# Attention's projections: rotation buffers in turn, a second norm's factor from the first norm's moments, leading semaphore values raised by ScalarE

## The diff under test

A second norm (`ln_1`) takes the moments of X from the first (`ln_0`) and makes its factor as (var * (1 + EPS) + EPS^2)^-0.5, so UN is made from X at once; the `again` rounds go. XB is made after the split of the last block. `side` and `turnedqk` get a second copy each, in the tile `hT[1]`, used by turns; the split's first and second subtraction are issued apart (`take_first`, `take_second`) with the next block's rotation between, and the copies have a semaphore each. The norms, cosine products and memsets of GpSimd stand in another order. ScalarE raises the leading values in place of GpSimd, in both stages.

```diff
-    def __init__(self, st, name):
-        self.stats = st.sb(name + "_stats", [P, NT, 6])
-        self.mv = st.sb(name + "_mv", [P, NT, 2])
+    def __init__(self, st, name, of=None):
+        self.again = of is not None
+        self.stats = of.stats if of else st.sb(name + "_stats", [P, NT, 6])
+        self.mv = of.mv if of else st.sb(name + "_mv", [P, NT, 2])
         self.ve = st.sb(name + "_ve", [P, NT])
         self.rs = st.sb(name + "_rs", [P, NT])
         self.negmean = st.sb(name + "_negmean", [P, NT])
         self.shift = st.sb(name + "_shift", [P, NT])
-        self.stats_done = st.sem(name + "_stats_done")
-        self.mean_var_ready = st.sem(name + "_mean_var_ready")
+        self.stats_done = of.stats_done if of else st.sem(name + "_stats_done")
+        self.mean_var_ready = of.mean_var_ready if of else st.sem(name + "_mean_var_ready")
         self.var_eps_ready = st.sem(name + "_var_eps_ready")
         self.rstd_ready = st.sem(name + "_rstd_ready")
         self.shift_ready = st.sem(name + "_shift_ready")
...
 
     c = slice(b * TT, b * TT + TT)
     g.wait_ge(ln.mean_var_ready, b * TT + TT)
-    g.tensor_scalar(ln.ve[:, c], ln.mv[:, c, 1], EPS, None, ALU.add).then_inc(ln.var_eps_ready, 1)
+    if ln.again:
+        g.tensor_scalar(ln.ve[:, c], ln.mv[:, c, 1], 1.0 + EPS, EPS * EPS, ALU.mult, ALU.add).then_inc(ln.var_eps_ready, 1)
+    else:
+        g.tensor_scalar(ln.ve[:, c], ln.mv[:, c, 1], EPS, None, ALU.add).then_inc(ln.var_eps_ready, 1)
     g.tensor_scalar(ln.negmean[:, c], ln.mv[:, c, 0], -1.0, None, ALU.mult).then_inc(ln.var_eps_ready, 1)
     g.wait_ge(ln.var_eps_ready, 2 * b + 2)
     g.tensor_tensor(ln.rs[:, c], ln.ve[:, c], core.half[:, c], ALU.pow).then_inc(ln.rstd_ready, 1)
...
 
         @block.gpsimd
         def _(g):
-            st.set_leads(g)
             g.memset(core.half[:], -0.5).then_inc(core.consts_set, 1)
             g.memset(xpad[:, 0:NCONV - 1], 0.0).then_inc(edge_set, 1)
             g.memset(nothing[:], 0.0).then_inc(nothing_set, 1)
...
 
         @block.scalar
         def _(act):
+            st.set_leads(act)
             for b in range(NB):
                 norm_scalar(act, ln_x, X, X1, b)
             act.wait_ge(vec_in, 32)
...
     tabs = st.sb("tabs", [P, NE * D])
     hT = [core.work[:, NB * p:NB * p + NB, :] for p in range(2)]
     ropes = A[:].rearrange("p (b t) d -> p b (t d)", t=TT)
-    side, turnedqk = ropes[:, 0:2, :], ropes[:, 2:4, :]
+    side, turnedqk = ([x[:, 2 * i:2 * i + 2, :] for x in (ropes, hT[1])] for i in range(2))
     va = [tabs[:, (4 + p) * T:(5 + p) * T].rearrange("p (t h c) -> p t h c", h=4, c=32) for p in range(2)]
     peak = [st.sb(f"peak{p}", [P, TT, 2, 2]) for p in range(2)]
     shift = [st.sb(f"shift{p}", [P, TT, 2, 64], BF16) for p in range(2)]
...
 
     qkv_in, rope_in, w_in = st.sem("qkv_in"), st.sem("rope_in"), st.sem("w_in")
     low_set, va_set = st.sem("low_set"), st.sem("va_set")
-    ln_0, ln_1, ln_2, ln_next = (Norm(st, n) for n in ("ln_0", "ln_1", "ln_2", "ln_next"))
+    ln_0, ln_2, ln_next = (Norm(st, n) for n in ("ln_0", "ln_2", "ln_next"))
+    ln_1 = Norm(st, "ln_1", of=ln_0)
     added = [st.sem("first_added"), st.sem("second_added")]
     un_turned, uT_ready, q_ready, k_ready = map(st.lead, ("un_turned", "uT_ready", "q_ready", "k_ready"))
     qk_ready, rot_ready, v_ready, v_kept = map(st.lead, ("qk_ready", "rot_ready", "v_ready", "v_kept"))
...
     at_turned, aT_ready, proj_ready, xa_ready, xa_added = map(st.sem, ("at_turned", "aT_ready", "proj_ready", "xa_ready", "xa_added"))
     xa_turned, xaT_ready, h1_ready, h1_gelu = map(st.lead, ("xa_turned", "xaT_ready", "h1_ready", "h1_gelu"))
     ffn_ready, x_done, bias_added = st.lead("ffn_ready"), st.lead("x_done"), st.sem("bias_added")
-    part_copied, rest_ready = st.sem("part_copied"), st.sem("rest_ready")
+    part_copied, rest_ready = [st.sem(f"part_copied{n}") for n in range(2)], st.sem("rest_ready")
 
 
 
...
 
         @block.gpsimd
         def _(g):
-            st.set_leads(g)
+
+            def times_cos(b):
+                g.wait_ge(qk_ready, LEAD + 2 * b + 2)
+                if b == 1:
+                    g.wait_ge(added[1], NT)
+                for x in range(2):
+                    g.wait_ge(rope_ready, LEAD + 2 * b + x - 3)
+                    g.tensor_tensor(side[b % 2][:, x, :], qk[:, x, :], cos[:], ALU.mult).then_inc(cos_ready, 1)
+
+            norm_pool(g, core, ln_1, 0)
+            norm_pool(g, core, ln_1, 1)
+            norm_pool(g, core, ln_1, 2)
+            g.wait_ge(rope_in, 16 * 3)
+            times_cos(0)
+            norm_pool(g, core, ln_1, 3)
+            times_cos(1)
+            norm_pool(g, core, ln_0, 0)
+            norm_pool(g, core, ln_0, 1)
+            times_cos(2)
+            norm_pool(g, core, ln_0, 2)
+            norm_pool(g, core, ln_0, 3)
+            times_cos(3)
             for p in range(2):
                 g.memset(shift[p][:], 0.0).then_inc(low_set, 1)
                 g.memset(va[p][:], 0.0).then_inc(va_set, 1)
             g.wait_ge(va_set, 2)
             for p in range(2):
                 g.memset(va[p][:, :, :, HD:HD + 1], 1.0).then_inc(va_set, 1)
-
-            def times_cos(b):
-                g.wait_ge(qk_ready, LEAD + 2 * b + 2)
-                for x in range(2):
-                    g.wait_ge(rope_ready, LEAD + 2 * b + x - 1)
-                    g.tensor_tensor(side[:, x, :], qk[:, x, :], cos[:], ALU.mult).then_inc(cos_ready, 1)
-
-            norm_pool(g, core, ln_0, 0)
-            norm_pool(g, core, ln_0, 1)
-            norm_pool(g, core, ln_1, 0)
-            norm_pool(g, core, ln_0, 2)
-            norm_pool(g, core, ln_1, 1)
-            norm_pool(g, core, ln_0, 3)
-            g.wait_ge(rope_in, 16 * 3)
-            times_cos(0)
-            norm_pool(g, core, ln_1, 2)
-            times_cos(1)
-            norm_pool(g, core, ln_1, 3)
-            times_cos(2)
-            times_cos(3)
             g.wait_ge(va_set, 4)
             g.wait_ge(v_kept, LEAD + NB)
 
...
             values(0, 0)
             values(1, 1)
             g.wait_ge(w_in, 16 * W_LOADS)
+            g.wait_ge(ln_0.normed, NT)
 
             def step(u, p, bias=None):
                 if bias is not None:
...
 
         @block.scalar
         def _(act):
+            st.set_leads(act)
             def keep_uT(b):
                 act.wait_ge(un_turned, LEAD + b + 1)
                 act.wait_ge(v_ready, LEAD + b - 1)
...
                     act.activation(qk[:, x, :], bank[:, 4 + x, :], ACT.Identity,
                                    bias=vec[:, BQ + x:BQ + x + 1]).then_inc(qk_ready, 1)
 
-            def keep_parts(b):
+            def keep_parts(b, n):
                 for x in range(2):
                     k = 2 * b + x
-                    act.wait_ge(rope_ready, LEAD + k + 1)
-                    if b >= 2:
-                        act.wait_ge(part_out[x][b % 2], 16 * PLACED)
-                    act.activation(part[b % 2][x][0], turnedqk[:, x, :], ACT.Identity).then_inc(part_copied, 1)
-                    act.wait_ge(rest_ready, k + 1)
-                    act.activation(part[b % 2][x][1], turnedqk[:, x, :], ACT.Identity).then_inc(part_copied, 1)
-
-            norm_scalar(act, ln_0, X, XB, 0)
-            norm_scalar(act, ln_0, X, XB, 1)
-            norm_scalar(act, ln_1, XB, UN, 0)
-            norm_scalar(act, ln_0, X, XB, 2)
+                    if n == 0:
+                        act.wait_ge(rope_ready, LEAD + k + 1)
+                        if b >= 2:
+                            act.wait_ge(part_out[x][b % 2], 16 * PLACED)
+                    else:
+                        act.wait_ge(rest_ready, k + 1)
+                    act.activation(part[b % 2][x][n], turnedqk[b % 2][:, x, :], ACT.Identity).then_inc(part_copied[n], 1)
+
+            norm_scalar(act, ln_1, X, UN, 0)
             act.wait_ge(qkv_in, 16 * 3)
             keep_uT(0)
-            norm_scalar(act, ln_1, XB, UN, 1)
+            norm_scalar(act, ln_1, X, UN, 1)
             keep_qk(0)
-            norm_scalar(act, ln_0, X, XB, 3)
+            norm_scalar(act, ln_1, X, UN, 2)
             keep_uT(1)
-            norm_scalar(act, ln_1, XB, UN, 2)
             keep_qk(1)
-            keep_parts(0)
-            norm_scalar(act, ln_1, XB, UN, 3)
+            keep_parts(0, 0)
             keep_uT(2)
+            norm_scalar(act, ln_1, X, UN, 3)
+            keep_parts(0, 1)
             keep_qk(2)
-            keep_parts(1)
+            keep_parts(1, 0)
             keep_uT(3)
+            keep_parts(1, 1)
             keep_qk(3)
-            keep_parts(2)
-            keep_parts(3)
+            keep_parts(2, 0)
+            keep_parts(2, 1)
+            keep_parts(3, 0)
+            keep_parts(3, 1)
+            for b in range(NB):
+                norm_scalar(act, ln_0, X, XB, b)
             act.preload_act_table(ACT.Exp)
 
 
...
                 v.wait_ge(added[1], b * TT + TT)
                 norm_stats(v, ln_0, X, b)
 
```

(58 more changed lines are left out.)

## The computation

```python
x = x + mamba(_layernorm(x, axis=-1), ...)
x = x + experts(_layernorm(x, axis=-1), ...)
x = x + attention(_layernorm(x, axis=-1), ...)     # the layer that the change is in
x = x + experts(_layernorm(x, axis=-1), ...)

def attention(x, ln1_g, ln1_b, Wqkv, bqkv, ...):   # 16 heads of 8
    normed = _layer_norm(x, ln1_g, ln1_b)          # a norm of what is normed already
    qkv = (normed @ Wqkv + bqkv).reshape(B, S, 3, H, hd)
    q = q * cos + _rotate_half(q) * sin
    k = k * cos + _rotate_half(k) * sin
    ...                                            # scores, softmax, values, projection
    x = x + attn_out                               # x is the normed input here
    ...                                            # second norm, feed forward
```

## The kernel as it stood

| | before |
|---|---|
| time, median of 3 (lowest to highest) | 882.92 us (879.12 to 883.43) |
| the profiled execution: its own time / its span | 881.48 us / 879.6 us |
| mean granted clock of TensorE | 0.877 |
| busy, share of the span | PE 76%, DVE 60%, ACT 48%, POOL 42% |
| 411.90 to 478.60 us: busy of 66.70 us | PE 27.45, DVE 45.93, ACT 31.04, POOL 31.73 us |
| granted clock in that stretch | 0.68 |

### Its profile

One profiled execution on the slowest core, in us unless ns is written; L12 is line 12 of the kernel. 1 busy time (PEld: TensorE's weight loads), 2 busy tenths in 40 slices (PEclk: granted clock), 3 DMA queues, 4 the chain that ended last, 5 costly groups with the idle time before them and its releaser, 6 DMA issues.

```text
span 879.6 us, 19166 instructions
## 1 busy us (share of the span) xinstructions
PE 669.6 (76%) x5374; PEld 465.0 (53%) x5374; DVE 528.8 (60%) x1542; ACT 426.4 (48%) x908; POOL 371.3 (42%) x438
## 2 busy tenths in 40 slices
PE   1993888887941799992454999999997930899990
PEld 0430333324730799992231665656654730899990
DVE  6537999994463366553658677777713552466554
ACT  4224777775310365661553256665667310455650
POOL 6200899996277254542642021000005276345551
PEclk9997899998975799996577599999997965899996
DMA  7979999902011222215226111111002011222215
GB/s 211 330 220 226 225 227 217 212 12 72 0 43 52 64 74 71 71 53 151 55 91 237 33 51 42 38 37 36 19 1 73 7 39 51 71 74 71 73 48 153
DMA packets 87531, 84.32 MB, mean 96 GB/s; under 512 B 12065, under 2 KB 76697, under 8 KB 87193
## 3 DMA queue, kind: packets, MB, share of 16 engines
q1 hardware_dynamic: 81816, 71.73, 32.3%
q0 software_dynamic: 5632, 11.58, 4.0%
HBM read 37.95 MB, written 45.33 MB: 95 GB/s over the span
## 4 chain that ended last, share of the span: by engine, by line
PE 35%; POOL 6%; DVE 4%; issue 3%; ACT 3%; DMA 1%; SPq 0%; POOLq 0%; DVEq 0%; ACTq 0%
PE bank L617 6%; PE bank L626 6%; PE bank L1755 5%; PE bank L1694 4%; POOL xrows L384 3%; PE bank L1697 3%; PE bank L1731 2%; PE bank L1724 2%; PE bank L1728 2%; PE bank L1831 1%; PE bank L1766 1%; DVE X L232 1%; PE bank L1839 1%; PE bank L610 1%; POOL t_ln_rs L214 1%
## 5 line engine op out<-in xcount | busy, mean ns | idle before, releaser
L1573 DVE TENSOR_REDUCE t_peak<-bank 128x1 f32<-128x512 f32 (+2 forms) x192 | 107.3, 598 | 37.3 <-PE bank L1697 36.4
L774 POOL TENSOR_TENSOR UN<-work 128x512 f32<-128x512 f32 x64 | 82.3, 1299 | 71.7 <-DVE work L958 71.7
L420 ACT ACTIVATE m_dx_tiles<-bank,m_e_b1all 128x128 f32<-128x128 f32 x224 | 63.8, 368 | 60.6 <-PE bank L617 60.6
L420 ACT ACTIVATE t_v_tiles<-bank,t_e_b1all 128x128 f32<-128x128 f32 x224 | 63.9, 368 | 60.1 <-PE bank L617 60.1
L958 DVE TENSOR_TENSOR_SCAN work<-bank,work 128x512 f32<-128x512 f32 x64 | 76.8, 1217 | 7.6 <-POOL UN L774 7.0
L1081 PE MATMUL bank<-UN,ident 128*128 128x512 f32 x128 | 70.0, 628 | 14.7 <-POOL UN L774 14.2
L392 POOL DMA_INDIRECT results<-m_XC,m_e_to_row x56 | 53.6, 958 | 64.0 <-DVE m_XC L534 62.7
L392 POOL DMA_INDIRECT results<-t_A,t_e_to_row x56 | 53.7, 958 | 63.5 <-DVE t_A L534 62.3
L524 DVE COPY UN<-w1all 128x512 f32 x112 | 48.0, 428 | 41.2 <-PE bank L617 34.6
L1360 POOL COPY t_tabs<-t_v_tiles 128x128 f32 (+1 forms) x16 | 4.7, 296 | 158.4 <-PE bank L1755 155.1
L617 PE MATMUL bank<-m_XC,UN 128*128 128x128 f32 x448 | 60.9, 281 | 0.0
(11 more groups left out here) (316 smaller groups left out, 1545.0 us busy)
## 6 DMA issues: line engine op xcount, KB each, us to landing
xrows<-m_nothing SPq DMA_DIRECT2D x25, 1032.0 KB, 19.4
w1all<-in_e_w SPq DMA_DIRECT2D x6, 1024.0 KB, 12.5
work<-results SPq DMA_DIRECT2D x16, 256.0 KB, 4.5
m_dx_tiles<-xrows SPq DMA_DIRECT2D x56, 64.5 KB, 1.9
t_v_tiles<-xrows SPq DMA_DIRECT2D x56, 64.5 KB, 1.8
t_tabs<-stacks SPq DMA_DIRECT2D x32, 96.0 KB, 2.2
work<-stacks SPq DMA_DIRECT2D x32, 96.0 KB, 2.1
m_tabs<-in_e_b SPq DMA_DIRECT2D x1, 1536.0 KB, 6.2
```

The lines of the kernel that those rows point to most:

```text
L420: ins = act.activation(e.hid[:, mp, f * P:f * P + P], core.tiles(2 + mp)[:, f, :], ACT.Gelu, bias=row(e.b1all, x)[:, f:f + 1])
L774: g.tensor_tensor(hc[:, k % 4, :], h[:, k % 2, :], c_sb[:, k % 2, :], ALU.mult).then_inc(hc_ready, 1)
L1573: v.tensor_reduce(peak[p][:, qt, a, ss[0]:ss[-1] + 1], bank[:, ACROSS[a], 0:len(ss) * w].rearrange("p (j n) -> p j n", n=w), AX_X, ALU.max ...
```

## Forecast, written ahead of the run

It took attention's projections to be bound by a chain of waits through all engines; 10 us from the opening and some 11 from the blocks sum to 21 us, all on the path, giving 862 us, 80% between 855 and 870.

## Measured

Run time went down by 2.8%.

| | before | after |
|---|---|---|
| time, median (lowest to highest) | 881.64 us (879.12 to 883.43) | 855.85 us (855.27 to 858.74) |
| ratio, 95% interval | | 0.9716 (0.9681 to 0.9751) |
| the profiled execution's span | 879.6 us | 853.4 us |
| VectorE's first join to the first turned block being kept | 18.64 us | 8.97 us |
| the same to VectorE's first peak read | 66.45 us | 43.57 us |

A forecast was written before the change was run, and what follows sets the result against it.

The forecast's parts named there:

- the two main terms: Attention's projections: 10 us gained up to the first turned block, some 11 us from there to the peak read.
- The opening: Start of attention's projections: GpSimd free at the moments, one norm round; block 0 kept from about 421 us, 10 us gained.
- The case against: ScalarE's costlier raising, VectorE and GpSimd slowing each other, and late XB outweigh the savings: 889 us; slower given 0.03.
- The blocks: First turned block to peak read: 37 us expected in place of 47.8, some 11 us less.
- a floor of 30: Same stretch: VectorE's own work, about 6 us a block for four blocks, plus a lead-in of about 6 us.
- the 8 us put down for every block: Projection blocks: GpSimd's 2.94 us cosine pairs, two norms of about 2 us each before some, and copies make about 8 us.
- The late XB: After the last split: XB's 16 activations, four groups of 1.65 us, end behind it while ScalarE should still be idle.

## Afterwards

### Why the prediction was right

The prediction was 862 us in a range of 855 to 870, 21 us below the 882.9 us known then; the kernel took 855.85 us, near the lower end and 25.8 us below the kernel before. The direction and the two main terms were right; the second was mis-sized, and a gain behind the projections was not in the sum.

**The main cause.** The time went out of the chain of waits in attention's projections, from VectorE's first join to its first read of the scores' peaks (the peak read), 66.45 us before and 43.57 after: 22.9 of the 26.2 us by which the spans differ. Undone one at a time, the parts cost, at the peak read: the second round of moments, with the old places of norms and XB, 13.1 us (the whole kernel 869.0 us in place of 855.9), the split's order 9.8 us (865.9 us), GpSimd's leading semaphore values (leads) and memsets at the start 2.8 us (857.7 us, by the whole time not clear of the changed kernel). They sum to 25.7, 2.8 more than all together, so they overlap somewhat.

**The opening: right.** Foreseen was that the first turned block is kept 10 us earlier, because the factor no longer waits for GpSimd's work at the start and the second norm needs no round of its own. It came 9.7 us earlier (18.64 to 8.97 us from the join). With the second round put back it came 7.4 us later; with leads and memsets put back on GpSimd, 2.35 us later.

**Leads or memsets: not told apart.** Before the change GpSimd first raised the leads, from 411.9 to 416.1 us, and then ran the four memsets and their ones, from 416.22 to 418.36; block 0's moments were there at 415.88, and the factor came 2.57 us behind them, after the change 0.09. The memsets ended last. From the chain of waits before (start, duration, what; L124 is a raise, L1332 the last of the ones):

```profile
412.02 0.02 POOLq L124
...
416.10 0.02 POOLq L124
...
418.19 0.17 POOL t_tabs L1332 x2
```

But raises of 4.2 us and memsets of 2.1 stood in one queue ahead of moments that came 4.0 us after its start: with the memsets alone gone the factor could have started at about 416.2 us, and with the leads alone gone the memsets would have ended at about 414, ahead of the moments. By this estimate, from the trace before, either move alone would have brought nearly the whole 2.5 us. No run separates them. The case against, that raising the leads costs ScalarE much, did not come about: it raises them while it waits for its first shift, and its wait of 18.20 us ended on GpSimd's shift.

**The blocks: mechanism right, size off.** From the first turned block to the peak read the prediction saw 37 us (its own terms, a lead-in of 6 and four blocks of 8, make 38): a floor of 30 from VectorE's own work and the rest from GpSimd's cosine pairs with two norms before some. It was 34.6 us. GpSimd did set the pace: with XB's norms taken out from between the cosine products (and the memsets kept ahead of them) the stretch took 31.7 us, close to the floor, and for blocks 2 and 3 its chain was VectorE's steps. So the place of these norms costs about 2.9 us. The mis-sized term is the 8 us put down for every block: from one cosine pair to the next it was 8.1 and 8.3 us where two norms stand between, and 4.9 us between blocks 0 and 1, where only one does.

**What the prediction did not separate: copies and order.** With both copies kept and each split issued whole the kernel took 865.86 us, with one copy 865.78. In the old order the second copy does nothing; 9 to 10 us come from issuing the halves of a split around the next block's rotation, on VectorE and ScalarE together. In the old order ScalarE and VectorE took turns at one block, copy, subtract, copy, subtract, and ScalarE kept the next turned block only behind that; with that order put back the last two turned blocks followed at 10.1 and 9.8 us, in the changed kernel at 4.5 and 6.1.

**The late XB: right.** Foreseen was that XB, made behind the last split, falls into ScalarE's idle time. Its 16 activations, 6.25 us, ran from 455.00 us, and the table for the exponentials was loaded by 462.5; ScalarE's next work came free at 466.3 us.

**Not in the sum.** 3.3 us of the span were gained behind the peak read. Most of it stands where TensorE's granted clock differs: in 5 us around the turning of the attention's result the granted clock was 0.66 before (a mean of stretches at 1.2 and at 2.4 GHz) and 1.00 after, 2.4 GHz throughout, the 16 transposes took 3.58 and 2.0 us and the first eight products of the feed forward 6.05 and 4.54. In the 5 us ahead of the turning TensorE was busy for 3.92 and 4.08 us at a granted clock of 1.00 in both, so the traces do not show why it fell in the one. In the traces of all six variants of the changed kernel, slower ones among them, the transposes took 2.0 us as well, while the eight products took 4.5 to 5.0 us in five of them and 6.17 us in the sixth, the one with the second round of moments back. So a part of this gain can come and go; as there is one trace of the kernel before, whether it belongs to the change stays open.

**Two engines at one time.** Where VectorE's subtraction pair ran wholly beside GpSimd's cosine pair, it took 3.21 us, elsewhere in that trace 1.28 to 1.39; GpSimd's four-column steps took 0.56 us beside such pairs and 0.24 otherwise. The Trainium skill, in "SBUF — State Buffer", section "Who interferes with whom", states that a VectorE instruction with two SBUF inputs contends with a GpSimd instruction that reads SBUF; this trace agrees, 3.21 against 1.28 us. VectorE's longer pair did not set the time here, since the chain ran through GpSimd at that point.

### What to carry to other kernels

Where engines hand one tile to and fro, the order in each engine's own queue can hold the next tile back as surely as a missing buffer: a second buffer pays only with an order that uses it, so cost the two together. When an engine is late for the first step of a chain, add up everything that stands ahead in its queue: here some fifty semaphore raises, 4.2 us, and four memsets with their ones, 2.1 us, against moments that came after 4.0 us. A task moved to the end of a queue may be what somebody else's first step waits for: with the norms moved behind the cosine products the peak read came 2.0 us later than in the changed kernel, because it waited for memsets behind them, and 2.9 us earlier once the memsets went ahead.

### What had not been expected

The second round of moments cost more than its place in the opening: put back alone it moved the first turned block by 7.4 us and the peak read by 13.1 us. And 2.9 us gained at the peak read can be too little to see at the end: the stretch from the first to the last expert's tile took between 104.6 and 107.0 us in these traces without any change to its program.
